# Re-ordering the events of a fused feed-forward / attention block: opening, chunk statistics, maxima turns and tail

**Profiler page.** How to read it: one execution, slowest core, us unless ns; L and a number is a source line. 1 busy time by engine, 2 the same in 40 slices (tenths; PEclk the granted TensorE clock), 3 DMA queues, 4 the chain that set the end, 5 groups by cost and what they waited for, 6 DMA issues and landing times.

```text
span 269.9 us, 6019 instructions; the slowest of 8 cores (265.8 to 269.9 us)
## 1 busy us (share of the span) xinstructions
PE 252.8 (94%) x2292; PEld 198.2 (73%) x2292; DVE 172.4 (64%) x508; ACT 137.0 (51%) x303; POOL 43.6 (16%) x110
## 2 busy tenths in 40 slices
PE   7999699999999999999979999799999999999892
PEld 7988578778897778886758888567656666677781
DVE  0542588835577665898565899646997899832233
ACT  2375223885223664223775005647577687677530
POOL 5000400005200007000105263104111111110100
PEclk9999999999999999999999999999999999999998
DMA  4998703079790204950001990044670000000001
GB/s 73 299 218 221 165 1 78 3 182 209 187 165 7 81 0 117 155 80 0 2 0 44 224 165 7 8 114 119 120 117 4 2 2 2 2 4 4 2 0 39
DMA packets 15820, 21.76 MB, mean 81 GB/s; under 512 B 3056, under 2 KB 14064, under 8 KB 15408
## 3 DMA queue, kind: packets, MB, share of 16 engines
q1 hardware_dynamic: 15792, 21.38, 37.4%
HBM read 15.48 MB, written 3.80 MB: 71 GB/s over the span
## 4 chain that ended last, share of the span: by engine, by line
PE 70%; DVE 9%; SPq 8%; ACT 5%; issue 4%; DMA 3%; DVEq 0%; ACTq 0%
PE ps L1196 24%; PE ps L1270 18%; PE ps L1387 7%; PE ps L1371 6%; PE ps L1338 6%; DMA mask<-in_need_row 3%; SPq L625 2%; PE ps L1328 2%; PE ps L1367 2%; PE ps L1347 1%; PE ps L1188 1%; DVE ps L1000 1%; ACT relu L833 1%; SPq L600 1%; PE ps L1394 1%
## 5 line engine op out<-in xcount | busy, mean ns | idle before, releaser
L1270 PE MATMUL ps<-wd,hT 128*128 128x256 f32 x256 | 58.4, 381 | 2.2 <-ACT hT L780 2.2
L1270 PEld LDWEIGHTS ps<-wd,hT 128*128 128x128 f32 x256 | 47.8, 190 | 8.9 <-ACT hT L780 2.8
L1196 PE MATMUL ps<-xT,wall 128*128 128x512 f32 x192 | 51.9, 415 | 0.7 <-DVE mxp L1000 0.6
L1000 DVE CUSTOM_DVE_ANT_0 ps<-ps,mask 128x512 f32<-128x512 f32 x64 | 43.3, 702 | 2.9 <-PE ps L1338 2.7
L1196 PEld LDWEIGHTS ps<-xT,wall 128*128 128x128 f32 x192 | 35.9, 189 | 8.6 <-DVE mxp L1000 0.9
L905 ACT ACTIVATE pr<-ps 128x512 f32<-128x512 f32 (+3 forms) x64 | 28.1, 496 | 12.0 <-PE ps L1371 12.0
L1371 PE MATMUL ps<-Q,K 128*128 128x128 bf16 (+6 forms) x384 | 26.3, 206 | 0.0
L1196 PE MATMUL ps<-wall,xT 128*128 128x264 f32 (+1 forms) x132 | 24.7, 325 | 0.8 <-ACT moe L843 0.6
L833 ACT ACTIVATE relu<-ps 128x512 f32<-128x512 f32 x32 | 19.1, 597 | 11.8 <-PE ps L1196 11.3
L1104 DVE TENSOR_REDUCE mxp<-ps 128x1 f32<-128x512 f32 x32 | 21.0, 686 | 4.4 <-PE ps L1338 4.3
L1371 PEld LDWEIGHTS ps<-Q,K 128*128 128x128 bf16 x384 | 21.4, 98 | 3.0 <-issue 1.1
(11 more groups left out here) (125 smaller groups left out, 369.9 us busy)
## 6 DMA issues: line engine op xcount, KB each, us to landing
k_parts_d<-parts SPq DMA_DIRECT2D x8, 384.0 KB, 3.9
K<-k_parts_d SPq DMA_DIRECT2D x4, 768.0 KB, 12.0
raw_x<-in_xT SPq DMA_DIRECT2D x8, 256.0 KB, 7.9
K<-ones SPq DMA_DIRECT2D x4, 512.0 KB, 6.1
K<-k_parts_d SPq DMA_DIRECT2D x4, 512.0 KB, 6.1
raw_u<-in_up_w SPq DMA_DIRECT2D x4, 256.0 KB, 7.7
wd<-in_down_w SPq DMA_DIRECT2D x1, 1024.0 KB, 11.5
x<-in_x SPq DMA_DIRECT2D x2, 512.0 KB, 8.6
```

What stands on the lines that cost most here:

```text
L1000: return nc.vector.tensor_tensor_reduce(scores, scores, mask[:, first:first + w], 1.0, LOWEST, ALU.add, ALU.max, dst)
L1196: mm = nc.tensor.matmul(dst, lhs(a, k), rhs(b, k), start=(n == 0), stop=(n == 3 * len(chunks) - 1))
L1270: mm = nc.tensor.matmul(ps[:, bank_of(ring), 0:D], hid[:, i, P * j:P * j + P], wd[:, i, :], start=(i == 0), stop=(i == IC - 1))
```

**Timings so far.**

- median of 3 runs: 272.84 us
- the profiled execution: 271.68 us, span 269.9 us on its slowest core (cores 265.8 to 269.9)
- TensorE matmul busy: 252.8 us (94% of the span)
- VectorE busy: 172.4 us (64%)
- ScalarE busy: 137.0 us (51%)
- GpSimd busy: 43.6 us (16%)
- chain that ended last: TensorE 70%, VectorE 9%, DMA queue 8%, ScalarE 5%, issue 4%, DMA 3%

**Task.**

```python
x = x + 0.5 * ffn(layernorm(x))          # x: 1 x 2048 x 256
x = x + attention(layernorm(x))          # 16 heads of 16, causal
x = x + 0.5 * ffn(layernorm(x))
# ffn(z): y = relu(z @ up)**2 @ down + (z @ expert) * (sum of the two largest of z @ gate)
#         up 256 x 1024, down 1024 x 256, expert 256 x 256, gate 256 x 8
#         return (y - mean) * rsqrt(var + 1e-5) * gamma + beta
# attention: Q, K, V = z @ W.T; softmax(Q K.T / 4, causal) @ V, then @ Wo.T
```

**Patch.** The opening: nine, then six identity products instead of 14 and 14; the centering and the splitting of the rows are cut into single steps (`column`, `sub`, `w_hi`, `w_lo`, `x_hi`, `x_lo`), interleaved; the first up tile waits for each operand by itself, with the second column mean inside it. The second chunk's statistics move from behind the first chunk's last up tile into the first chunk's third down product. The turns of the normalized rows come one event earlier for the later chunks, and both at one place for the first. Group maxima are turned five pieces after they are complete, not three. A maximum is fed before the second half of a down product, not behind it. In the last attention phase the turn of the sums comes two steps later for all but the first group, and the wait on the read sums is looser; its two sum banks are cleared over 128 columns, not 512. The last row turn of the last chunk takes the next bank of the k ring instead of always bank 3. In the tail the order of the last turns, projection and down halves is different.

```diff
--- before.py
+++ after.py
@@ -49,7 +49,7 @@
 LOWEST = -3.0e38
 SCALE = float(DH) ** -0.5
 KB = 1024
-TURN_AFTER = 3
+TURN_AFTER = 5
 TURN_LATE = 9
 FACTOR_AFTER = 4
 TURN_B = 5
@@ -57,7 +57,6 @@
 LATE = PHASES - 1
 RUN = 2
 LAG = 4
-LATE_TURN_BANK = 3
 SUM_BANKS = (1, 2, 3, 1)
 
 
@@ -179,30 +178,48 @@
         add(("root", kind, c))
         add(("rows", kind, c))
 
-    add(("warm", "first"))
-    add(("center", 0))
-    add(("xsplit", 0, 0))
-    add(("xsplit", 0, 1))
-    add(("warm", "second"))
-    add(("center", 1))
+    def center(n):
+
+        for step in ("column", "sub", "w_hi", "w_lo"):
+            add((step, n))
+
+    def split_rows(c, k):
+
+        add(("x_hi", c, k))
+        add(("x_lo", c, k))
+
+    add(("warm", 9))
+    add(("column", 0))
+    add(("warm", 6))
+    add(("x_hi", 0, 0))
+    add(("sub", 0))
+    add(("x_lo", 0, 0))
+    add(("w_hi", 0))
+    add(("x_hi", 0, 1))
+    add(("w_lo", 0))
+    add(("x_lo", 0, 1))
     for c in range(NC):
         last = c == NC - 1
         for i in range(IC):
             add(("up", c, i))
+            if c == 0 and i == 0:
+                for step in ("sub", "w_hi", "w_lo"):
+                    add((step, 1))
             if c and i == 0:
                 statistics("b", c - 1)
             if c and i == 2:
                 normal_rows("b", c - 1)
             if last and i == TURN_B:
                 add(("preexp",))
-            if c and i in (TURN_B, TURN_B + 1):
-                add(("turn", "b", c - 1, i - TURN_B))
+            for h in range(2):
+                if c and i == TURN_B + h - (c > 1) - (c == 1) * h:
+                    add(("turn", "b", c - 1, h))
             if c == 1 and i in (1, 3, 4):
                 add(("split_qkv", 1 + (i > 1) + (i > 3)))
             if c == 0 and i % 2 == 0 and i < 2 * QU - 2:
-                add(("center", 2 + i // 2))
-            if c == 0 and i >= IC - 2:
-                statistics("a", i - (IC - 2))
+                center(2 + i // 2)
+            if c == 0 and i == IC - 2:
+                statistics("a", 0)
             if c >= 2:
                 feed(early, 1, "max0m")
         if c:
@@ -217,12 +234,14 @@
             if c >= 2:
                 feed(early, 1, "max0")
             add(("down0", v))
+            if v == 2:
+                statistics("a", 1)
             if not last and j in (1, 2):
-                add(("xsplit", c + 1, j - 1))
+                split_rows(c + 1, j - 1)
+            if c >= 2:
+                feed(early, 1, "max0")
             add(("down", v))
             add(("root2", v))
-            if c >= 2:
-                feed(early, 1, "max0")
         if not last:
             add(("norm", v))
 
@@ -241,7 +260,7 @@
 
         f, g, kt = steps[i]
         at = kt - first_key(f)
-        if at == 1 and NG * f + g:
+        if at == (3 if f == LATE and g else 1) and NG * f + g:
             add(("accT", f - (g == 0), (g - 1) % NG))
         elif (f, g, at) == (1, 0, 3):
             add(("attT", 0))
@@ -260,7 +279,7 @@
             if isinstance(e, int):
                 feed(late, e, "max1")
             elif e[0] == "early":
-                feed(early, len(early), "max0")
+                feed(early, e[1], "max0")
             else:
                 add(e)
         if done >= LAG:
@@ -271,8 +290,8 @@
 
     end = NC - 1
     pair(("v", end - 1, 0), ("norm", NT - 1), ("stats", "b", end, TC - 1), ("mean", "b", end))
-    pair(("v", end - 1, 1), ("root", "b", end), 2)
-    pair(("v", end - 1, 2), ("early",))
+    pair(("v", end - 1, 1), ("early", 1), ("root", "b", end), 2)
+    pair(("v", end - 1, 2), ("early", len(early)))
     pair(("v", end - 1, 3), ("rows", "b", end))
     pair(("turn", "b", end, 0), 1)
     pair(("turn", "b", end, 1), 1)
@@ -290,17 +309,17 @@
     add(("hid", 0, 1))
     add(("attT", OT - 1))
     add(("hturn", 0, 0))
+    add(("hturn", 0, 1))
     add(("proj", OT - 1))
-    add(("hturn", 0, 1))
+    add(("moe", NT))
     add(("turn", "a", second, 0))
-    add(("moe", NT))
+    add(("down0", NT))
     statistics("a", second)
     add(("hid", 1, 0))
     add(("hid", 1, 1))
-    add(("down0", NT))
+    add(("down", NT))
     add(("hturn", 1, 0))
     add(("hturn", 1, 1))
-    add(("down", NT))
     add(("root2", NT))
     add(("moe", NT + 1))
     add(("norm", NT))
@@ -343,7 +362,11 @@
             banks[e] = (ring[used[ring[0]] % 2],)
             used[ring[0]] += 1
         elif e[0] == "turn":
-            banks[e] = (LATE_TURN_BANK,) if e[1:] == ("b", NC - 1, 1) else (e[3],)
+            if e[1:] == ("b", NC - 1, 1):
+                banks[e] = (rings["k"][used[2] % 2],)
+                used[2] += 1
+            else:
+                banks[e] = (e[3],)
         elif e[0] in ("q", "mturn", "accT", "attT", "proj"):
             banks[e] = (0,)
     return banks
@@ -632,7 +655,7 @@
 
             for event in ORDER:
                 kind, *what = event
-                if kind == "xsplit":
+                if kind == "x_lo":
                     c, k = what
                     if c + 2 < NC:
                         sp.wait_ge(xs_lo, KC * c + k + 1)
@@ -794,10 +817,10 @@
             nc.scalar.activation(scratch[:], eps_t[:], ACT.Sqrt).then_inc(act_own, 1)
             for event in ORDER:
                 kind, *what = event
-                if kind == "center":
+                if kind == "w_hi":
                     n = what[0]
                     weight_hi(split_part(n, 0), centered[:, n % 2, :, 0:raw_part(n)[3]], w_centered, n + 1)
-                elif kind == "xsplit":
+                elif kind == "x_hi":
                     c, k = what
                     act.wait_ge(xT_loaded[c][k], 16)
                     if c >= 2:
@@ -1004,15 +1027,16 @@
             nc.vector.memset(ones[:], 1.0).then_inc(ones_ready, 1)
             for event in ORDER:
                 kind, *what = event
-                if kind == "center":
+                if kind == "sub":
                     n = what[0]
                     raw, loaded, count_loaded, w = raw_part(n)
                     v_.wait_ge(mean_done, n + 1)
-                    part = centered[:, n % 2, :, 0:w]
                     means = ps[:, MEAN_BANKS[n], 0:w].rearrange("p (a n) -> p a n", a=1)
-                    nc.vector.tensor_tensor(part, raw, means.broadcast_to([P, KC, w]), ALU.subtract).then_inc(w_centered, 1)
-                    weight_lo(split_part(n, 1), part, split_part(n, 0), n + 1)
-                elif kind == "xsplit":
+                    nc.vector.tensor_tensor(centered[:, n % 2, :, 0:w], raw, means.broadcast_to([P, KC, w]), ALU.subtract).then_inc(w_centered, 1)
+                elif kind == "w_lo":
+                    n = what[0]
+                    weight_lo(split_part(n, 1), centered[:, n % 2, :, 0:raw_part(n)[3]], split_part(n, 0), n + 1)
+                elif kind == "x_lo":
                     c, k = what
                     v_.wait_ge(xs_hi, KC * c + k + 1)
                     nc.vector.tensor_tensor(xT[c % 2][1][:, k, :], raw_x[:, c % 2, k, :], xT[c % 2][0][:, k, :].bitcast(F32),
@@ -1123,7 +1147,9 @@
                     else:
 
                         v_.wait_ge(max1_free, len(MAX1))
-                    nc.vector.memset(ps[:, bank, :], 0.0).then_inc(acc_zeroed, 1)
+                    g = SUM_BANKS.index(bank)
+                    part = ps[:, bank, :] if bank == 1 else ps[:, bank, P * g:P * g + P]
+                    nc.vector.memset(part, 0.0).then_inc(acc_zeroed, 1)
                 elif kind == "accT":
 
                     f, g = what
@@ -1212,22 +1238,48 @@
                 pe.wait_ge(xT_hi, n)
                 pe.wait_ge(xT_lo, n)
 
+            def column_mean(n):
+
+                raw, loaded, count, w = raw_part(n)
+                if n == 0:
+                    pe.wait_ge(mean_ready, 1)
+                pe.wait_ge(loaded, count)
+                for k in range(KC):
+                    mm = nc.tensor.matmul(ps[:, MEAN_BANKS[n], 0:w], mean_t[:], raw[:, k, :], start=(k == 0), stop=(k == KC - 1))
+                mm.then_inc(mean_done, 1)
+
+            def first_up():
+
+                dst = ps[:, bank_of(("up", 0, 0)), :]
+
+                def term(a, b, k, **flags):
+                    return nc.tensor.matmul(dst, wu[a][:, k, 0:P], xT[0][b][:, k, :], **{"start": False, "stop": False, **flags})
+
+                pe.wait_ge(w_hi, 1)
+                pe.wait_ge(xs_hi, 1)
+                term(0, 0, 0, start=True)
+                pe.wait_ge(xs_lo, 1)
+                term(0, 1, 0)
+                pe.wait_ge(xs_hi, KC)
+                term(0, 0, 1)
+                column_mean(1)
+                pe.wait_ge(w_lo, 1)
+                term(1, 0, 0)
+                term(1, 0, 1)
+                pe.wait_ge(xs_lo, KC)
+                term(0, 1, 1, stop=True).then_inc(up_done, 1)
+
             pe.wait_ge(consts_ready, 1)
             for event in ORDER:
                 kind, *what = event
                 if kind == "warm":
 
```

(17 more changed lines are left out.)

**After the run.** Run time went up by 0.54%.

The changed kernel takes 273.49 us (median of 20 runs, 271.33 to 275.35), the kernel before 271.94 us on the same chips (20 runs). The ratio is 1.0054, 95% interval 1.0033 to 1.0075: a slowdown of half a per cent. 269.0 us was forecast. Each median is over all runs of a kernel, and each ratio leaves out the runs in which part of the chip was slower.

What follows compares the result with a forecast made beforehand. Across the middle TensorE, busy nearly all the time, was taken to bound the kernel. Terms of 0.6, 2.0, 0.6, 0.9, 0.4 and 0.6 made 5.1 us; about 3.8 us was kept, giving 269.0 us, range 266.8 to 271.2.

Steps and rivals of the forecast that it cites:

- the earlier feed of the maxima: Last chunk: feeding the maxima earlier was to remove TensorE's 0.6 us wait at the first up tile.
- the two microseconds of an earlier first up tile: Opening: TensorE starts the up tiles some 2 us sooner; counted as no gain, since beta's transfer sets the time.
- 1.3 us ahead of the first maximum turn: Last chunk: late group-maximum turn and earlier row turns were to remove this wait; with q's, 2.0 us.
- 0.7 us ahead of q: Last chunk: the same late group-maximum and earlier row turns were to remove this wait before q.
- the 1.5 us at the last row turn: Last chunk, before k: the late turn in the ring's bank was to remove about 0.9 us of this wait.
- The 0.6 us for the scaled product in the first chunk: At 37.07 us: moving the second statistics from ahead of the first route was to remove this TensorE wait.
- the terms of the sum that lie there: Maximum turn and q 2.0 us, first up tile 0.6, looser wait on the sums 0.4, tail 0.6.
- What was set aside for VectorE: VectorE, over 85% busy in some stretches, would take part back as new waits: 5.1 us cut to about 3.8.
- the slow side: Thinner warming leaves TensorE's clock low into the up tiles; second statistics delay VectorE's maxima: about 274.5 us, chance 0.04.

**Why the prediction was wrong.**

The forecast was 269.0 us, faster by over 1%; the change came out at 273.49 us, 0.5% slower than before (1.0033 to 1.0075).

**Main cause.** The step that failed is the earlier feed of the maxima. The forecast counted it as a gain of 0.6 us at an up tile and did not follow what the new order does at the end of the last down product, where the list goes over to the scores. With the maxima alone fed behind both down halves again, the otherwise changed kernel took 267.82 us, 0.9797 of the kernel before, against 1.0054: with the group turns five pieces late, that one move costs 2.6% of the time. About half of the loss needs the late turns too: with the turns alone put back to three pieces the kernel took 270.21 us, 0.9939 of before. From the first score tile to k of the last chunk, before needs 12.15 us (mean of eight cores), the change 19.05 us, and the change with the maxima put back 12.0 us. The 6.9 us divide in three, each read from cores or runs:

- *VectorE behind the last down product, about 2.0 us.* VectorE works in list order. One masked maximum always stood ahead of the addition that frees the down product's bank of PSUM; the moved one now stands there too, and the second score tile waits 2.3 us, where it had no wait before. With only GpSimd's order mended the stretch is 14.15 us on the cores with full clock, 2.0 us over before. With the feed moved alone in the kernel before, that wait is 1.7 us, the stretch grows by 1.8 us and the kernel takes 1.0102 of before (1.0015 to 1.0189). The moved maximum itself takes 0.7 us; what makes up the rest of the wait was not separated.
- *GpSimd held, about 3.25 us.* The earlier feed puts the fourth group's maxima on GpSimd ahead of the last tile's root. Before its steps it must wait for the third group's turn, which the five-piece delay has put two score pairs behind. So the root, whose input is there at 160.55 us, starts at 165.43 us; VectorE waits 5.2 us for it, and TensorE 2.7 us for VectorE's copy (core 5). Neither move does this alone. Moving just the fourth group's steps behind the root in GpSimd's own order gave 270.49 us, 0.9927 of before, against 1.0054. The size is the 17.40 us of the two cores of the change with full clock, less the 14.15 us of that run's two. The Trainium skill, page "Perfetto Trace Analysis", section "Tensor Engine Instruction (MATMUL, LD_WEIGHTS)", calls the queues of ScalarE, VectorE and GpSimd strict FIFO. The trace agrees: GpSimd idled 6.9 us, and for the last 3.6 us of them the root stood ready behind the steps that waited.
- *The lower clock, about 1.65 us in the mean, up to 3.6 us on one core.* Between 160 and 176 us six of the eight cores of the change had a granted clock of 0.68 to 0.89; their TensorE had idled 2.3 us in front of the second score tile and 2.5 to 2.9 us at the turn. On core 5 six products that take 0.95 us at 2.4 GHz took 1.63 us. With the maxima behind, or the turns three pieces late, all eight were at 1.00 there. The page "TensorE: Matmul & The Clock Gate" of the Trainium skill, section "What's actually happening", says that the default state is the throttled one and activity releases it; the order of events on these six cores, idle first and low clock behind, agrees.

**The opening is worth nothing: the number held, the reason in part.** The forecast gave the two microseconds of an earlier first up tile no value, as the transfer of beta sets when ScalarE can go on. With the opening alone in the kernel before, the time was 273.15 us against 272.52 us beside it, ratio 1.0012 (0.9969 to 1.0054). Three of its eight cores show that reason: TensorE idles 1.0 to 3.0 us for squares that stand behind beta's statistics. The five others have no such wait.

**The waits that were to go did go.** Of the waits in the last chunk, 1.3 us ahead of the first maximum turn, 0.7 us ahead of q and 0.6 us at the first up tile are not in the profile of core 5 after, and the 1.5 us at the last row turn is 0.4 us. The 0.6 us for the scaled product in the first chunk is gone there too. From the first up product of chunk 1 to the first score tile the change is 3.9 us shorter, and behind the last k 1.6 us: 5.5 us, where the terms of the sum that lie there make 3.6 us. It would be more without a wait that was not forecast: on six of the eight cores TensorE waits 0.3 to 1.2 us for a Relu of ScalarE early in chunk 1. Which of the moves behind the last k won the 1.6 us was not tried. With the maxima behind, the late group turn is worth some 1.2% (0.9797 against 0.9917).

**What was set aside for VectorE was mis-sized.** The forecast took 1.3 us off because VectorE is over 85% busy there. The direction was right; but a share cannot tell which instruction stands ahead of which, and the cost was 6.9 us. It also looked for the slow side in the wrong place: in a cold clock in the opening and in the second statistics. The kernel with only the maxima put back keeps both and takes 0.9797 of before. The clock that mattered was lost some 150 us into the kernel.

**What to carry to other kernels.**

When one list sets the order of all engines, moving an event moves it on every engine, and each must be walked separately at the places where stages meet: what now stands ahead of the instruction that frees the next stage's bank of PSUM? Look for circles, in which a slow helper engine waits for a turn that a delay has put behind the consumers of the helper's next result. And try moves that share a resource in a square (neither, each alone, both), not in a row: here turning the maxima later made the kernel some 1.2% faster or some 1.2% slower, depending on where they were fed.

**What the runs showed beyond that.**

An idle stretch of TensorE of only 2.3 us was followed by a lower clock on six of eight cores, and not on two, when nothing but GpSimd's order was mended in the changed kernel; with 1.7 us in that place, in two other kernels, all eight cores kept 1.00 there. In the change itself, the stretch from the first score tile to k of the last chunk took 17.4 us on the two cores that kept the clock and 21.0 us on another. What decides which cores lose the clock was not tried.

The clock also has a part in what the late turns are worth. With the turns three pieces late, in the changed kernel with the maxima behind or ahead, the granted clock between 134 and 142 us was 0.79 to 0.82 on five or four of the eight cores, behind waits of 0.4 and 1.1 us in which TensorE was busy 1.5 of 3 us on one of them. With the turns five pieces late it was 1.00 there. With the maxima behind, the cores that lost it took 119.2 us from the first up product of chunk 1 to the first score tile, the others 117.5 us, and the kernel with late turns 116.8 us.

One profiled execution of each kernel is a thin base for totals. In the profiles the mean span of the cores fell by 0.3 us (268.7 to 268.4 us). Over all runs its median is 268.7 us for the change (20 runs) and 268.1 and 267.4 us for before (21 and 13 runs, beside the experiments), so the mean core seems to have become slower too, and not only the slowest.
